# Last two tiles' output stores moved from GpSimd to SyncE, and tile 0's gates put ahead of tile 1's norm on VectorE

## The edit

SyncE issues the eight stores of the last two tiles (`sp_st_y`) with two semaphores of its own, `st_z0` and `st_z1`, and waits for them at its end; GpSimd keeps the other tiles' stores and waits for those alone. On VectorE `dve_gates_a` of tile 0 now comes ahead of `dve_ln1_apply` of tile 1. Beside this, five semaphores `sf_un` become one and two unused ones go.

```diff
--- before.py
+++ after.py
@@ -106,10 +106,10 @@
     "ld_k0", "ld_k1", "ld_k2", "ld_k3", "ld_v0", "ld_v1", "ld_v2", "ld_v3",
 
     "st_k0", "st_k1", "st_k2", "st_v0", "st_v1", "st_v2", "st_v3",
-    "sf_c", "sf_un0", "sf_un1", "sf_un2", "sf_un3", "sf_un4", "sf_v0", "sf_v1", "sf_v2", "sf_v3",
+    "sf_c", "sf_un", "sf_v0", "sf_v1", "sf_v2", "sf_v3",
     "sf_k0", "sf_k1", "sf_k2", "sf_v4", "sf_v5", "sf_v6", "sf_v7",
     "st_c", "st_un0", "st_un1", "st_un2", "st_un3", "st_un4",
-    "st_q0", "st_q1", "st_o0", "st_o1", "st_y0", "st_y1",
+    "st_q0", "st_q1", "st_o0", "st_o1", "st_y0", "st_y1", "st_z0", "st_z1",
 
     "x_mm", "x_ev", "t_xn", "t_un", "t_k0", "t_k1", "t_k2", "ld_qt0", "ld_qt1", "ld_qt2", "ld_qt3",
     "t_p0", "t_p1", "t_p2", "t_p3", "t_p4", "t_r0", "t_r1", "t_r2",
@@ -119,11 +119,11 @@
 
     "ln_st", "ln_ag", "ln_var", "ln_as", "ln_rstd", "ln_nm", "ln_ap", "x3_ap", "x3_mm", "x3_ev", "x3_apd", "x3_evd",
 
-    "g_mm", "g_cp", "g_dv", "g_top", "g_ex", "g_pm", "g_ch", "c_mm", "c_ev", "y_mm", "y_add",
+    "g_mm", "g_cp", "g_dv", "g_top", "g_ex", "g_ch", "c_mm", "c_ev", "y_mm", "y_add",
 
     "kv_mm", "kv_ev", "rope_t", "rope", "q_mm", "q_ev", "o_mm", "o_add",
 
-    "s_mm", "a_sel", "a_max", "a_exp", "pm", "a_rcp", "av_mm", "av_ev", "av_t",
+    "s_mm", "a_sel", "a_max", "a_exp", "pm", "a_rcp", "av_mm", "av_ev",
 )
 Sems = namedtuple("Sems", SEMS)
 
@@ -247,11 +247,11 @@
         self.st_k = (S.st_k0, S.st_k1, S.st_k2)
         self.sf_v = (S.sf_v0, S.sf_v1, S.sf_v2, S.sf_v3, S.sf_v4, S.sf_v5, S.sf_v6, S.sf_v7)
         self.vf_sb = self.v_sb + self.k_sb
-        self.sf_un = (S.sf_un0, S.sf_un1, S.sf_un2, S.sf_un3, S.sf_un4)
         self.st_v = (S.st_v0, S.st_v1, S.st_v2, S.st_v3)
         self.ld_c = (S.ld_c0, S.ld_c1)
         self.st_un = (S.st_un0, S.st_un1, S.st_un2, S.st_un3, S.st_un4)
         self.st_y = (S.st_y0, S.st_y1)
+        self.st_z = (S.st_z0, S.st_z1)
         self.st_q = (S.st_q0, S.st_q1)
         self.ld_qs = (S.ld_qs0, S.ld_qs1)
         self.ld_os = (S.ld_os0, S.ld_os1)
@@ -522,7 +522,7 @@
 
 
     if f < G:
-        e.wait_ge(K.sf_un[f], 16)
+        e.wait_ge(K.S.sf_un, 16 * len(range(R.OFF, G)))
     else:
         e.wait_ge(K.st_un[f % G], 16 * len([j for j in range(max(R.OFF, G), f + 1) if j % G == f % G]))
 
@@ -1168,8 +1168,8 @@
     dve_ln1_stats(e, K, 0)
     dve_ln1_apply(e, K, 0)
     dve_ln1_stats(e, K, 1)
+    dve_gates_a(e, K, own, 0)
     dve_ln1_apply(e, K, 1)
-    dve_gates_a(e, K, own, 0)
     for f in range(G):
         for s in range(4):
             dve_y(e, K, R, f, s)
@@ -1747,7 +1747,7 @@
         else:
             e.wait_ge(K.S.t_un, 16 * (f - G + 1))
         e.dma_start(out=K.unTs[f - R.OFF], in_=K.unT[f % G]).then_inc(
-            (K.sf_un if f < G else K.st_un)[f % G], 16)
+            K.S.sf_un if f < G else K.st_un[f % G], 16)
 
 
 def pool_first(e, K):
@@ -1995,13 +1995,10 @@
                 load_wo(e, K, R, 9 + h)
             if h == 7 and 1 <= i < R.NQ:
                 pool_oT(e, K, R, i)
-            if h % 2 == 0 and 0 <= i - 4 < R.NQ and i != R.NQ + 2:
+            if h % 2 == 0 and 0 <= i - 4 < R.NQ - 2:
                 pool_st_y(e, K, R, i - 4, h // 2)
-            if h == 7 and i == R.NQ + 1:
-                for s in range(4):
-                    pool_st_y(e, K, R, R.NQ - 2, s)
     for s in range(2):
-        e.wait_ge(K.st_y[s], 32 * R.NQ)
+        e.wait_ge(K.st_y[s], 32 * (R.NQ - 2))
 
 
 
@@ -2235,6 +2232,12 @@
     e.dma_start(out=K.cu[i % 2], in_=K.cTd[i]).then_inc(K.ld_c[i % 2], 16)
 
 
+def sp_st_y(e, K, R, i, s):
+    e.wait_ge(K.S.y_add, 4 * (R.NT + i) + s + 1)
+    e.dma_start(out=K.yd[i][:, s * 512:(s + 1) * 512],
+                in_=y_place(K, R, 4 * i + s)[0]).then_inc(K.st_z[s % 2], 16)
+
+
 def sp_phase_b2(e, K, R):
     S = K.S
     for i in range(R.NQ + 4):
@@ -2257,6 +2260,11 @@
                 sp_u(e, K, R, i - 2, h // 2 + 2)
             if h in (4, 6) and o1:
                 sp_u(e, K, R, i - 1, h // 2 - 2)
+    for i in (R.NQ - 2, R.NQ - 1):
+        for s in range(4):
+            sp_st_y(e, K, R, i, s)
+    for s in range(2):
+        e.wait_ge(K.st_z[s], 16 * 4)
 
 
 def each_role(e, K, program):
```

## What the kernel has to compute

```python
def _L0_ffn_ref(x, gate_w, lora_A, lora_B):      # TOP_K 2, E 8 experts, R 16, SCALING 2
    probs = softmax(xf @ gate_w.T)
    w, sel = top_k(probs, 2);  w = w / sum(w)
    combine = zeros((T, E)).at[arange(T)[:, None], sel].add(w)
    h = einsum('td,erd->ter', xf, lora_A)
    return einsum('ter,te,eor->to', h, combine, lora_B) * SCALING

# _L0_attn_ref: 16 heads of 128, rotary q and k, causal window of 1024, softmax, @ wo
x = hidden_states                                # (4, 4096, 2048) f32
x = x + 0.5 * _L0_ffn_ref(_layernorm(x), gate_w, lora_A, lora_B)
x = x + _L0_attn_ref(_layernorm(x), wq, wk, wv, wo)
x = x + 0.5 * _L0_ffn_ref(_layernorm(x), gate_w, lora_A, lora_B)
```

## Where the time went without the edit

| | |
|---|---|
| time, median of 3 | 1548.15 us (1546.65 to 1629.76) |
| profiled execution, its own time | 1539.08 us |
| its span, slowest core (core 0) | 1537.5 us; the other cores 1513.3 to 1532.4 |
| busy on core 0 | PE 91%, DVE 61%, ACT 43%, POOL 26% |
| granted clock, all cores | 0.967 to 0.975 |
| busy from 1526.4 to 1537.5 us | PE, DVE, ACT and POOL 0 us |

### Profiler output for the unedited kernel

One profiled execution on the slowest core, in us unless ns is written; L12 is line 12 of the kernel. 1 busy time (PEld: TensorE's weight loads), 2 busy tenths in 40 slices (PEclk: granted clock), 3 DMA queues, 4 the chain that ended last, 5 costly groups with the idle time before them and its releaser, 6 DMA issues.

```text
span 1537.5 us, 38207 instructions; the slowest of 8 cores (1513.3 to 1537.5 us)
## 1 busy us (share of the span) xinstructions
PE 1402.4 (91%) x12404; PEld 876.1 (57%) x12404; DVE 942.3 (61%) x1870; ACT 658.1 (43%) x1427; POOL 393.8 (26%) x773
## 2 busy tenths in 40 slices
PE   3789996999999899999999999969989999999994
PEld 2444443444444444799999999844545555555552
DVE  5742534664665541366778888854657777777753
ACT  2332111222212114345565565574656656556541
POOL 6010001122122112111114454450111343333321
PEclk8799998999999999999999999979999999999996
DMA  9999446999999569579999999996999999999862
GB/s 196 188 198 192 124 120 151 181 183 181 171 192 156 150 170 333 180 134 159 184 175 171 193 187 173 194 290 152 172 177 215 200 212 195 194 199 206 181 145 85
DMA packets 455049, 279.05 MB, mean 181 GB/s; under 512 B 378640, under 2 KB 410640, under 8 KB 452544
## 3 DMA queue, kind: packets, MB, share of 16 engines
q1 hardware_dynamic: 398672, 161.07, 55.5%
q0 software_dynamic: 53296, 112.82, 32.1%
q10 hardware_dynamic: 2880, 2.62, 0.6%
HBM read 156.52 MB, written 65.60 MB: 144 GB/s over the span
## 4 chain that ended last, share of the span: by engine, by line
PE 68%; DMA 9%; issue 7%; ACT 6%; DVE 6%; SPq 3%; ACTq 0%; DVEq 0%; POOL 0%; POOLq 0%
PE ps_all L631 27%; PE ps_all L737 15%; PE ps_all L900 9%; PE ps_all L827 6%; PE ps_all L791 5%; DMA work<-work 4%; SPq L2010 2%; DMA kT_s<-work 2%; ACT work L1648 2%; PE ps_all L564 2%; DVE stat L1011 2%; DMA xu<-x_ext 1%; ACT work L1564 1%; PE ps_all L934 1%; ACT work L1596 1%
## 5 line engine op out<-in xcount | busy, mean ns | idle before, releaser
L631 PE MATMUL ps_all<-w,work 128*128 128x512 bf16 x2304 | 517.5, 383 | 2.1 <-DMA work<-work 1.1
L631 PEld LDWEIGHTS ps_all<-w,work 128*128 128x128 bf16 x2304 | 225.6, 99 | 273.2 <-issue 13.2
L1264 DVE TENSOR_REDUCE nm<-ps_all 128x1 f32<-128x1024 f32 (+7 forms) x288 | 292.7, 1017 | 123.1 <-PE ps_all L802 105.1
L1564 ACT ACTIVATE work<-ps_all,nm 128x1024 bf16<-128x1024 f32 (+7 forms) x226 | 216.7, 959 | 182.3 <-DVE nm L1264 167.3
L900 PE MATMUL ps_all<-w,work 128*128 128x512 bf16 x1152 | 282.3, 383 | 12.9 <-DVE work L1120 7.1
L737 PE MATMUL ps_all<-work,w 128*128 128x128 bf16 x4608 | 279.6, 219 | 3.4 <-ACT work L1554 1.8
L737 PEld LDWEIGHTS ps_all<-work,w 128*128 128x128 bf16 x4608 | 263.0, 98 | 11.7 <-issue 4.1
L900 PEld LDWEIGHTS ps_all<-w,work 128*128 128x128 bf16 x1152 | 106.2, 98 | 120.9 <-issue 22.1
L1011 DVE BATCH_NORM_STATS2 stat<-xu 128x6 f32<-128x512 f32 x192 | 128.6, 689 | 52.6 <-DMA xu<-x_ext 38.3
L791 PE MATMUL ps_all<-w,work 128*128 128x512 bf16 (+3 forms) x520 | 138.7, 345 | 16.8 <-ACT work L1648 13.9
L1857 POOL TENSOR_TENSOR work<-work,mwt_sb 128x128 bf16<-128x128 bf16 x160 | 71.3, 445 | 280.3 <-DMA work<-work 229.1
(11 more groups left out here) (107 smaller groups left out, 1490.9 us busy)
## 6 DMA issues: line engine op xcount, KB each, us to landing
tab<-x_ext SPq DMA_DIRECT2D x72, 256.0 KB, 4.3
y<-work POOLq DMA_DIRECT2D x72, 256.0 KB, 4.3
xu<-x_ext SPq DMA_DIRECT2D x15, 1024.0 KB, 7.9
xu<-wq SPq DMA_DIRECT2D x13, 1024.0 KB, 8.1
work<-unT_s SPq DMA_DIRECT2D x18, 512.0 KB, 5.0
w<-kT_s POOLq DMA_DIRECT2D x36, 256.0 KB, 5.5
w<-v_s POOLq DMA_DIRECT2D x36, 256.0 KB, 4.4
w<-wv POOLq DMA_DIRECT2D x16, 512.0 KB, 35.6
```

What stands on the lines that cost most here:

```text
L631: i = e.matmul(K.bank(kv_bank(r)), K.unT[t % G][:, c * 128:(c + 1) * 128], K.w(w, qd, c), start=(c == 0), stop=(c == NCH - 1))
L1264: e.reduce_max(K.nm[:, n % 4:n % 4 + 1], reg[:, 0:128 * len(kv)], axis=AX, negate=True).then_inc(S.a_max, 1)
L1564: e.activation(p[:, 0:w], K.ps[:, (n % 2) * 1024:(n % 2) * 1024 + w], AF.Exp, bias=K.nm[:, n % 4:n % 4 + 1], accum_out=K.sums[:, n % 16:n ...
```

## Expected

Between the opening and the end, TensorE (91% busy) was taken to set the pace, with VectorE's chain of waits at the start. The sum was 1548.15 - 1.3 - 1.2 - 0.5 = 1545.1 us, range 1539 to 1550.

## Timing with the edit

About level: a run takes 0.31% less time than it did.

The changed kernel takes 1543.71 us (median of 19 runs) against 1549.47 us for the kernel before (also 19): the ratio is 0.9969 with a 95% interval of 0.9954 to 0.9984, so about 4.8 us faster (0.0031 x 1549.47). Three of the 19 runs before, of 1629.76 to 1754.53 us, were in a slower state of the chip and are left out of the ratio. The gain is well inside 2%, and clear of the measurement's uncertainty.

What follows compares the result with a forecast made beforehand.

Steps and rivals of the forecast that it cites:

- 1.3 for the opening: VectorE at the start: gates ahead of tile 1's norm bring the first y add about 1.8 us earlier; 1.3 us counted.
- 1.2 for stores asked for and landing sooner: Last stores at the end: SyncE issues some 0.5 us sooner than GpSimd and they land 0.7 us sooner, giving 1.2.
- 0.5 for the chance that GpSimd's closing shrinks: After the last issue: if GpSimd's closing depends on outstanding stores, another 1 to 4 us goes; 0.5 us counted.
- The feared way to slower: Opening: tile 1's norm and loads land in worse order, TensorE waits about 2 us, the tail gives nothing; 1550 us.

## Review

### Why the prediction was right in sum and wrong in its terms

- The forecast was a gain of 3.0 us, to 1545.1: 1.3 for the opening, 1.2 for stores asked for and landing sooner, 0.5 for the chance that GpSimd's closing shrinks. The measured gain is about 4.8 us (ratio 0.9969, 0.9954 to 0.9984) and the median 1543.71 us, inside the range of 1539 to 1550. The terms behind it don't match what was measured: the opening's was lost, the landing's was 0.5, and the closing's about 4.7 us. That the sum came out near is luck, as the errors of the terms cancelled in part: 1.3 and 0.7 too much, 4.2 too little.
- **The main cause is GpSimd's closing drain.** Before, GpSimd awaited the last stores, and its DRAIN of 4.70 us stood behind that wait while all other engines stood still. With the wait on SyncE, whose DRAIN takes 0.05 us, GpSimd's drain begins 13 us before the last addition ends. From the last y addition to the end the even cores took 12.4 us before and 7.2 after; 4.65 of the 5.2 us are the drain's. With the stores alone moved, the kernel took 0.9951 times the time before and this stretch 6.9 to 7.0 us. The prediction had this as "if GpSimd's closing depends on stores still outstanding, another 1 to 4 us goes" and counted 0.5. Both the size and the condition were off: the drain takes its time whether or not stores are outstanding. With SyncE asking for the stores and GpSimd only awaiting them, the drain still took 4.05 us and the closing 11.3 to 11.5 us. With GpSimd asking and SyncE awaiting, the drain began before the last store had landed, took 4.70 us, and the closing shrank to 8.7 us; the total of that variant did not follow (ratio 1.0015, 0.9985 to 1.0045, where the closing would give 0.9976), as it spent more time in the middle, for a cause not shown. The drain's length was a row of the trace before (4704 ns at the closing line), and the chain of waits, which ended at the last store's issue, didn't show it.
- **The term "issue some 0.5 us sooner and landing 0.7 sooner, 1.2 us" was mis-sized: it was 0.5 us** on the mean of the even cores (4.8 us from the last addition to the last landing before, 4.3 after; 4.7 and 4.6 on core 0). The first half came true: SyncE's last ask on core 0 began at 1520.9 us, 0.1 behind the end of the last addition, where GpSimd's began 0.6 behind it. The second half was nothing: from its ask to its landing the last store took 4.1 to 4.5 us on SyncE's path and 4.0 to 4.6 on GpSimd's, 4.25 on the mean of both. The prediction took 2.1 us from another store of SyncE, of half the bytes (128 KB against 256), and 2.8 us for GpSimd from the median of its last eleven stores, where the last four took 3.8 to 4.1 us. The Trainium skill, in "DMA: Bandwidth & Descriptors" (section "Specifications"), gives a first byte after about 0.6 us on SyncE's path and about 1 us on GpSimd's. The trace doesn't show that difference at the landing of these stores, and the measurement decides.
- **The term "opening, 1.3 us" was won and lost again.** As forecast, the gates filled VectorE's wait for ScalarE, the small rstd operations of ScalarE cost 0.2 us (VectorE's wait for the exponential grew from 0.47 to 0.67), and with the gates alone changed the time from tile 0's gate matmuls to the first y addition fell from 8.4 to 6.4 us (means of the even cores), 2.0 where 1.8 was forecast. In the profiled execution of the whole change the addition came only 0.8 us earlier (24.4 to 23.6), since its first loads landed later (on core 0 the gate weights by 0.3 us, and the y matmuls waited 1.12 us for theirs). At 80 us the changed kernel was still 1.2 us ahead. Then tile 5's statistics waited for the tile's input, which let them start at 93.1 us before and 93.6 after, on the mean of the even cores: on core 0 the wait grew from 2.53 to 4.88 us. The load was asked for sooner with the lead (3.0 us on core 0) but took 13.4 us to land instead of 11.0. By the next stage, at 166 us, nothing was left: the transposes that open it began at 165.5 us before and 166.1 after. The prediction did say that input loads could absorb the lead, but looked at 233 us and kept most of it, as it held VectorE nearly saturated up to 60 us; it was busy 79% of the time from 25 to 60 us on core 0. With this load asked for some 12 us sooner (at 68.6 us), the kernel with the gates ahead was 2.4 us ahead of the one with the norm ahead at the first y addition, at tile 5's statistics and at the next stage (161.8 and 164.2 us), which shows that the load had swallowed the lead. With the gates alone the kernel took 1.0018 times the time before (0.9976 to 1.0060), with the stores alone 0.9951 (0.9917 to 0.9985).
- The feared way to slower, tile 1's norm coming too late for TensorE, didn't happen: the norm ended at 22.70 us, and TensorE's transposes of it began at 23.78, directly behind the first two y matmuls.
- What stays open: whether the opening adds up to a microsecond to the total, or costs some, can't be told from times, since the intervals of the separate parts are 0.3 to 0.4% to either side. The traces show no lead at 166 us. Three variants with the gates ahead (the gates alone, and the two that split asking and awaiting between GpSimd and SyncE) spent some 2.5 to 4 us more before their closing than the kernel before, on the mean of the even cores; the changed kernel's gain shows no such price.

### What to carry to other kernels

Look at what each engine does after its last useful instruction: the closing drains stand at the closing line in the trace and may be missing in the chain of waits. Here the drain of GpSimd took 4.0 to 4.7 us and SyncE's 0.05, and about 2.6 us passed ahead of each. So GpSimd should be done with its work, its waits above all, some 7 us before the end (an estimate: 2.6 and 4.0 to 4.7), and a cheaper engine should await the last stores. And before a lead in the opening is counted, find the next load that isn't asked for earlier or doesn't land earlier; here the load was asked for 3 us sooner on core 0 and landed only 0.6 us sooner, and the lead that met it was worth nothing until the load was moved well ahead.

### What the runs showed of the hardware

- GpSimd's closing DRAIN took the same time on all even cores of a profiled execution, to 10 ns, wherever it stood: 4703 to 4704 ns in the kernel before, with the gates alone, and with GpSimd asking and SyncE awaiting; 4050 to 4060 ns in the changed kernel, with the stores alone and with GpSimd awaiting SyncE's stores. The first group has GpSimd ask for 72 stores of y, the second for 64. So eight stores fewer go with 0.65 us less drain; on the odd cores it is 9.29 against 8.64 us, the same 0.65 (and 9.75 with GpSimd asking and SyncE awaiting, which doesn't fit and is unexplained). Why the drain grows with them was not tried.
- About 2.6 us passed on the even cores between the last wait of an engine and its drain (on core 0, 1530.0 to 1532.6 on GpSimd before, 1525.4 to 1528.0 on SyncE after; 2.5 to 2.9 us before and after on the others). In that gap the trace has one packet of the instruction queue (q14), some 1 us behind the wait: on all four even cores behind GpSimd's wait before and behind SyncE's after, and on core 0 of the changed kernel behind GpSimd's wait too (1504.6 to 1507.3). On core 1 of the changed kernel SyncE's drain follows its wait after 0.1 us (1511.1 to 1511.2), and no such packet lies there. This points to the loading of code; no run tried it.
- The Trainium skill, in "Perfetto Trace Analysis" (section "Sequencer-only Instruction (DRAIN, etc)"), says that the start shown for a DRAIN is the moment at which its semaphores are satisfied and execution begins. By that reading the 4.70 us are execution and not a wait on a semaphore; the trace agrees, as the drain kept its length when it began before the last store had landed.
